# Nine-tap convolution and value product of an image kernel: three taps by diagonal matmuls on TensorE, half of one row's head sums on GpSimd

### What does this kernel compute?

```python
# layer 0: attention over the 8 heads of one pixel
scores = einsum('bnhwd,bmhwd->bnmhw', Q, K) / hd ** 0.5
attn = softmax(scores, axis=2)
a = einsum('bnmhw,bmhwd->bnhwd', attn, V)       # sum over m, 8 heads of 8
x_attn = a @ W_O
...
# layer 1: filters made from the spectrum
fgn_in = concatenate([mag, phase], axis=1)
local = hardswish(dwconv3(conv1x1(fgn_in, fgn_l1_w), fgn_dw_w))   # 3x3, each channel alone
gate = sigmoid(conv1x1(mean(local), fgn_gc_w, fgn_gc_b))
filters = conv1x1(local * gate, fgn_head_w, fgn_head_b)
```

### What does the change do?

In attention GpSimd adds, for row 0 of each chunk, the products of heads 4 to 7 to those of heads 0 to 3 (512 numbers for each partition), after it has made the products of row 1; TensorE then transposes four slices of that row and not eight. In the convolution TensorE makes the taps 3, 4 and 5 of every group by matmuls with diagonal weights into PSUM, and VectorE adds that bank once. GpSimd makes the three diagonal matrices at the start of the stage of each image. TensorE's order is local(0), local(1), row_taps(0), local(2), row_taps(1) and so on.

```diff
+        PAIRED_ROW = 0
 ...
                     pe.wait_ge(s_pv_products, im * (NCH * RPC) + RPC * c + r + 1)
-                    for m in range(NH):
+                    if r == PAIRED_ROW:
+                        pe.wait_ge(s_pv_paired, im * NCH + c + 1)
+                    for m in range(NH // 2 if r == PAIRED_ROW else NH):
                         i = pe.matmul(bank(BANK_SUM, W, r * W), pvv[:, r, m], IDN, ...
 ...
+                pairs = PV[(u - 2) % 2].rearrange("p (h m r c) -> p h r m c", h=2, r=RPC, m=NH // 2)[:, :, PAIRED_ROW]
                 for r in range(RPC):
                     pool.tensor_tensor(pv[:, r], ...
+                    if r == PAIRED_ROW + 1:
+                        pool.wait_ge(s_pv_products, im * (NCH * RPC) + RPC * c + PAIRED_ROW + 1)
+                        pool.tensor_tensor(pairs[:, 0], pairs[:, 0], pairs[:, 1], ALU.add).then_inc(s_pv_paired, 1)
 ...
+            def row_taps(g):
+                pe.wait_ge(s_local_copied, im * NC1 + g + 1)
+                if g >= 2:
+                    pe.wait_ge(s_dw_taps, dw_count(im, g - 2))
+                n = (CUT[g + 1] - CUT[g]) * QY
+                for j, t in enumerate(ON_PE):
+                    i = pe.matmul(bank(3 + g % 2, n), DIAG[:, j * P:(j + 1) * P], dw_src(g, t), start=(j == 0),
+                                  stop=(j == len(ON_PE) - 1))
+                i.then_inc(s_pe_taps, 1)
+            local(0)
+            pe.wait_ge(s_diag_made, (im + 1) * len(ON_PE))
+            for g in range(1, NC1):
+                local(g)
+                row_taps(g - 1)
+            row_taps(NC1 - 1)
 ...
-        N_DVE = T9 - len(HELPED)
+        ON_PE = (3, 4, 5)
+        DIAG = area(25088, len(ON_PE) * P)
+        FIRST_DVE = (0, 1, 2) + HELPED
+        LATER_DVE = (0, 1, 2)
+        N_FIRST, N_DVE = len(FIRST_DVE) + 1, len(LATER_DVE) + 1
 ...
-                for t in range(T9 if g == 0 else N_DVE):
+                for n, t in enumerate(FIRST_DVE if g == 0 else LATER_DVE):
 ...
+                dve.wait_ge(s_pe_taps, im * NC1 + g + 1)
+                dve.wait_ge(s_dw_taps, dw_count(im, g, (N_FIRST if g == 0 else N_DVE) - 1))
+                dve.tensor_tensor(cut(AC, g), cut(AC, g), bank(3 + g % 2, (CUT[g + 1] - CUT[g]) * QY),
+                                  ALU.add).then_inc(s_dw_taps, 1)
 ...
+            pool.wait_ge(s_spectrum_padded[0], (im + 1) * 64)
+            for j, t in enumerate(ON_PE):
+                pool.tensor_tensor(DIAG[:, j * P:(j + 1) * P], IDN, DW[:, t:t + 1].broadcast_to([P, P]),
+                                   ALU.mult).then_inc(s_diag_made, 1)
```

More of the change, by code:

```diff
@@ L196, in build @@
         s_q_copied = sem("s_q_copied")
+        s_pv_paired = sem("s_pv_paired")
         s_qk_pool = sem("s_qk_pool")
@@ L237, in build @@
         s_taps_paired = sem("s_taps_paired")
+        s_pe_taps = sem("s_pe_taps")
+        s_diag_made = sem("s_diag_made")
         s_taps_summed = sem("s_taps_summed")
@@ L752, in c_pe, with local @@
             pe.wait_ge(s_half_tan, (im + 1) * NB2)
-            for g in range(NC1):
+            def local(g):
                 if g < NP:
@@ L780, in dw_count @@
         def dw_count(im, g, n=None):
-            each = T9 + (NC1 - 1) * N_DVE
+            each = N_FIRST + (NC1 - 1) * N_DVE
             if g == 0:
-                return im * each + (T9 if n is None else n)
-            return im * each + T9 + (g - 1) * N_DVE + (N_DVE if n is None else n)
+                return im * each + (N_FIRST if n is None else n)
+            return im * each + N_FIRST + (g - 1) * N_DVE + (N_DVE if n is None else n)
         def c_act(act, im):
@@ L828, in c_dve @@
                 out_ = a3[:, CUT[g]:CUT[g + 1]]
-                for t in range(T9 if g == 0 else N_DVE):
+                for n, t in enumerate(FIRST_DVE if g == 0 else LATER_DVE):
                     w = DW[:, t:t + 1]
-                    if t == 0 and g == 0:
+                    if n == 0 and g == 0:
                         dve.tensor_scalar(out_, dw_src(g, t), w, None, ALU.mult).then_inc(s_dw_taps, 1)
                         continue
-                    if t == 0:
+                    if n == 0:
                         dve.wait_ge(s_taps_summed, im * (NC1 - 1) + g)
@@ L837, in c_dve @@
                     else:
-                        dve.wait_ge(s_dw_taps, dw_count(im, g, t))
+                        dve.wait_ge(s_dw_taps, dw_count(im, g, n))
                         acc = out_
```

### What does the profiler show before the change?

How to read it: one execution, slowest core, us unless ns; L and a number is a source line. 1 busy time by engine, 2 the same in 40 slices (tenths; PEclk the granted TensorE clock), 3 DMA queues, 4 the chain that set the end, 5 groups by cost and what they waited for, 6 DMA issues and landing times.

```text
span 25999.8 us, 417659 instructions
## 1 busy us (share of the span) xinstructions
PE 22362.5 (86%) x126340; PEld 17215.7 (66%) x126340; DVE 18617.9 (72%) x22541; ACT 16031.6 (62%) x31745; POOL 15408.6 (59%) x7633
## 2 busy tenths in 40 slices
PE   7898888988889888898888988889888898888888
PEld 6566666666666666666666666666666666666666
DVE  7677776777767777677676676766767667676676
ACT  6565665656656566565665656656566665666656
POOL 6565565655656656566565665655656556566565
PEclk9999999999999999999999999999999999999999
DMA  1111111111111111111111111111111111101111
GB/s 22 38 26 38 25 25 38 26 38 25 25 38 26 38 25 25 38 26 38 25 26 37 27 38 27 25 36 27 38 29 23 36 27 38 31 21 36 29 36 31
DMA packets 952915, 796.01 MB, mean 31 GB/s; under 512 B 70450, under 2 KB 861138, under 8 KB 951604
## 3 DMA queue, kind: packets, MB, share of 16 engines
q1 hardware_dynamic: 951668, 780.04, 13.5%
HBM read 138.57 MB, written 134.22 MB: 10 GB/s over the span
## 4 chain that ended last, share of the span: by engine, by line
PE 45%; DVE 23%; ACT 9%; issue 9%; DMA 5%; SPq 4%; DVEq 2%; POOL 2%; ACTq 0%; POOLq 0%
DVE arena L953 6%; PE ps L369 5%; DVE parts L947 5%; DMA arena<-arena 4%; PE ps L1146 3%; PE ps L337 3%; SPq L1341 3%; DVE ps L500 3%; PE ps L384 2%; PE ps L621 2%; PE ps L1030 2%; PE ps L1190 2%; PE ps L1032 2%; PE ps L420 2%; PE ps L913 2%
## 5 line engine op out<-in xcount | busy, mean ns | idle before, releaser
L993 POOL TENSOR_TENSOR arena<-arena 128x1152 f32<-128x1152 f32 x2080 | 5638.8, 2747 | 558.6 <-ACT arena L981 532.3
L1314 POOL TENSOR_TENSOR parts<-arena,vectors 64x520 fp32r<-64x520 f32 x2048 | 2894.8, 1413 | 3827.8 <-ACT parts L1204 3748.5
L581 POOL TENSOR_TENSOR arena<-arena 128x1024 f32<-128x1024 f32 x2048 | 3975.5, 1976 | 146.7 <-DVE arena L533 146.7
L981 ACT ACTIVATE arena<-ps 128x512 f32<-128x512 f32 (+1 forms) x6240 | 2779.0, 528 | 1640.3 <-DVE arena L953 1268.8
L569 POOL TENSOR_TENSOR arena<-arena 128x1024 f32<-128x1024 f32 x1024 | 2394.2, 2360 | 2064.7 <-ACT arena L447 1804.1
L947 DVE TENSOR_REDUCE parts<-ps 128x128 fp32r<-128x1152 f32 x2080 | 2849.0, 1370 | 379.2 <-PE ps L913 376.2
L913 PE MATMUL ps<-parts 128*128 128x128 f32 x18720 | 2772.9, 294 | 312.3 <-ACT parts L963 299.1
L953 DVE TENSOR_REDUCE arena<-arena 128x128 f32<-128x1152 f32 x2080 | 2842.4, 1367 | 1.0
L1146 PE MATMUL ps<-parts,w_conv 128*128 128x512 f32 x9216 | 2755.3, 445 | 7.6 <-DVE parts L1264 7.6
L913 PEld LDWEIGHTS ps<-parts 128*128 128x128 f32 x18720 | 2490.1, 199 | 343.7 <-ACT parts L963 301.8
L929 PE MATMUL ps<-tables,arena 128*128 128x128 f32 x18720 | 2420.7, 275 | 78.4 <-POOL arena L993 78.4
(11 more groups left out here) (172 smaller groups left out, 48930.5 us busy)
## 6 DMA issues: line engine op xcount, KB each, us to landing
arena<-arena SPq DMA_DIRECT2D x2048, 128.0 KB, 2.5
x_chan<-x_dram SPq DMA_DIRECT2D x512, 256.0 KB, 4.3
out_dram<-x_chan SPq DMA_DIRECT2D x512, 256.0 KB, 3.9
arena<-arena SPq DMA_DIRECT2D x384, 152.0 KB
arena<-arena SPq DMA_DIRECT2D x128, 384.0 KB, 8.4
arena<-arena SPq DMA_DIRECT2D x384, 108.0 KB, 2.7
arena<-arena SPq DMA_DIRECT2D x64, 512.0 KB, 5.1
arena<-arena SPq DMA_DIRECT2D x64, 480.0 KB, 7.1
```

What stands on the lines that cost most here:

```text
L581: pool.tensor_tensor(pv[:, r], pb[:, r].unsqueeze(4).broadcast_to(shape), v[:, r].unsqueeze(2).broadcast_to(shape), ALU.mult).then_inc(s_p ...
L981: act.activation(e[:, t0:t0 + n_taps], l[:, t0:t0 + n_taps], ACT.Exp).then_inc(s_filt_exp, 1)
L993: pool.tensor_tensor(d, e, win, ALU.mult).then_inc(s_filt_products, 1)
L1314: pool.tensor_tensor(lay3(XW2[mu % 2], XPW)[part_], x_rows, vec_of("unit")[part_].unsqueeze(2).broadcast_to([C, 4, XPW]), ALU.mult).then_i ...
```

### What were the times without the change?

| | |
|---|---|
| median of 3 executions | 25974.48 us (25974.03 to 25987.92) |
| profiled execution, own time | 26001.89 us |
| its span in the profile | 25999.8 us |
| TensorE matmul busy | 22362.5 us, 86% |
| VectorE busy | 18617.9 us, 72% |
| ScalarE busy | 16031.6 us, 62% |
| GpSimd busy | 15408.6 us, 59% |
| four steady attention steps (56.21 us): TensorE, VectorE, ScalarE, GpSimd busy | 56.19, 51.98, 46.65, 49.66 us |
| convolution stage of one image (60.00 us): the same | 18.93, 37.18, 20.10, 16.33 us |

### What was predicted before the run?

It took GpSimd (13.85 us) to bound the new attention step and TensorE (5.1 us per group) the convolution; attention nothing plus convolution 32 x 2.7 = 86 us off 25974 gave 25890 us, range 25780 to 26000.

### What happened to the run time?

Change in run time: -0.51%.

The changed kernel takes 25854.26 us (median of 5 executions, 25841.35 to 25859.95), against 25987.92 us for the kernel before in 5 executions beside it (25974.03 to 25995.24). The ratio is 0.9949, with a 95% interval of 0.9938 to 0.9960: 134 us less. The profiled execution of it took 25855.16 us.

A forecast was written before the change was run, and what follows sets the result against it.

The forecast's parts named there:

- TensorE sets the attention step, and four transposes of 0.11 us are worth 0.44 us.: Steady attention: TensorE is busy 56.19 of 56.21 us, so four transposes fewer save 0.44 us of a 14.05 us step.
- GpSimd's sum takes 1.4 us and makes GpSimd the bound at 13.85 us.: Steady attention: the 512-element sum, scaled from 1.13 us for 416, lifts GpSimd from 12.46 to 13.85 us, above TensorE's 13.6.
- Fill and drain take back what the steady steps gain, so attention counts as nothing.: Attention's fill and drain: 1.4 us more on a step or two cancels the steady steps' 2 us per image.
- In the convolution VectorE's taps paced the stage, TensorE's pace of 5.1 us per group takes over, and the moves start 2.7 us earlier.: Convolution: VectorE saves about 1.4 us per group, TensorE's 5.1 us replaces 6.1, and moves start 2.7 us earlier per image.
- The gain of the convolution arrives in full.: Convolution into total time: all 2.7 us per image count, 32 x 2.7 = 86 us off 25974.

### Why was the prediction right in direction and range, and wrong about attention?

The prediction was 25890 us, 86 us less than before, with a range that held the measured 25854.26 us, and it gave the whole gain to the convolution. Measured were 134 us less, and only about half of them come from there: with the attention part alone the kernel took 25894.9 us, 88 us less than before; with the convolution part alone 25911.61 us, 71 us less. That the range held is owed to its width: a gain as large as the convolution's was missing from the sum. The main cause of the outcome is therefore double: TensorE's step in attention became shorter, from 13.91 to 13.64 us in the mean of eleven steady steps of each image, and the convolution stage reached its moves 2.9 us earlier.

- *TensorE sets the attention step, and four transposes of 0.11 us are worth 0.44 us.* Right about the bound: with the four transposes gone and no sum on GpSimd, the steady step was 13.64 us, the same as with the sum. Too large as a size: 0.27 us came in the mean, with the sum and without it. On the chain of waits of one step the other 0.17 us stand in the matmul behind the shortened row, which took 1.03 us where it had taken 0.86; why it does was not tried.
- *GpSimd's sum takes 1.4 us and makes GpSimd the bound at 13.85 us.* Wrong in size. The instruction took 1.28 us and held GpSimd for 1.23 us, so GpSimd needs 13.6 us, which is what TensorE needs as well. The two end together. The row of 416 elements that it was scaled from took 1.13 us; another sum of that size took 1.07 us in the same stage, which scales to 1.32, and the start of the new sum overlaps the instruction ahead of it.
- *Fill and drain take back what the steady steps gain, so attention counts as nothing.* This is the step that failed. The first four steps took 52.4 us before and after. In the drain the sum does stand on the chain, with 1.27 us, and GpSimd ends its last products 1.2 us later relative to its last step; but from there to the next stage it is 1.26 us shorter (31.43 us to 30.17). So attention kept its 11 x 0.27 = 3.0 us per image, less 0.2. The drain does charge for the sum, but less than was predicted: with the four transposes saved, leaving the sum out made the drain 0.67 us shorter per image and the kernel 22 us faster (25872.72 us against 25894.9), where the prediction had 2 us per image for fill and drain. It is not the saved transposes that pay for the sum there: with the sum put in and all 32 transposes kept, the stretch behind the last products was shorter still, 29.72 us, and the kernel took 25953.76 us against 25980.28.
- *In the convolution VectorE's taps paced the stage, TensorE's pace of 5.1 us per group takes over, and the moves start 2.7 us earlier.* Right in its mechanism: the chain of waits runs along TensorE's 1x1 convolution and its new taps at 3.00 + 2.10 us per group, and the first move starts 2.9 us earlier. The size is partly luck. From one group's pair sums to the next it took 5.84 us before, not 6.1, and takes 5.09 us now, so three groups give 2.2 us and not 3; another 0.55 us came between the last pair sums and the first move (6.90 us to 6.35), which the prediction did not count. With the three taps left out altogether GpSimd's low parts start 2.7 us earlier still, so their work is the new limit.
- *The gain of the convolution arrives in full.* Not quite: 0.91 us per image, 29 us in all, go back in the filter loop, for a reason that the prediction did not have.

That reason is TensorE's clock. The windows view gives a stretch, its length, busy us and instructions of TensorE's matmuls, its weight loads, VectorE, ScalarE and GpSimd, then the granted clock, the share of DMA and GB/s. It shows the filter loop of one image of the kernel before, 12.5 us after its first matmul, and then two stretches of an image of the kernel after, 12 and 16 us after its first; this image is one of the seven in which the clock came back latest.

```profile
13417.00:13421.00 4.00, 4.00 (x33) 3.91 (x31) 3.11 (x4) 2.55 (x10) 2.74 (x1) 0.90 0.00 0
```

```profile
2054.50:2058.50 4.00, 4.00 (x22) 4.00 (x21) 2.10 (x3) 1.74 (x6) 3.01 (x2) 0.50 0.00 0
2058.50:2063.50 5.00, 5.00 (x28) 4.72 (x28) 3.37 (x4) 2.38 (x7) 2.72 (x1) 0.65 0.00 0
```

In both kernels TensorE enters the loop at the lower of its two levels, a granted clock of 0.50, after some 10 us without work. In the first it rises during the stretch shown; in the second the full clock comes about 6 us later, counted from the first matmul of the loop, and TensorE, busy all the while, does 22 matmuls in 4 us and not 33. Summed over the first 25 us of the loop, the half clock lasted 13.7 us in the mean before and 15.8 us after. Half of the 2 us more is the 1 us that the loop grew, and from image to image the length of the loop follows this time almost exactly (correlation over 0.999 in both kernels). The convolution part alone has it too (0.6 us), the attention part alone hardly (0.2 us), and leaving the taps out, with no new matmul in the stage, does not remove it (0.7 us): a loss of this size needs no diagonal matmul.

What the traces show is that the loop starts earlier and the clock mostly does not follow. Counted from the first matmul of the convolution stage, the loop began at 49.65 us before and at 46.79 us after. The full clock came at 62.7 to 63.6 us in 30 of the 32 images before (at 69.6 us in the other two); after, it came at 59.1 to 60.3 us in 9 images, at 62.5 to 63.1 us in 16 and at 66.0 to 66.4 us in 7. So in 23 of 32 images it came about when it had come before, or later, although the loop had begun 2.9 us earlier. With the taps left out it came at 59.3 to 60.1 us in all images, the loop having begun at 44.46 us. The times near 66 us are seen only with the diagonal matmuls in the stage, where the granted clock also fell later, some 32 us after the stage's first matmul against 22 us without them. Why the clock comes back when it does, and what part these matmuls have in it, was not tried.

The clock also belongs to the drain of attention. In one image of each kernel, before and then after, the stretch from the end of the last transposes to the transform had this granted clock (same columns):

```profile
13257.79:13287.09 29.30, 17.91 (x43) 6.52 (x41) 5.97 (x8) 19.85 (x29) 0.00 (x0) 0.78 0.00 1
```

```profile
13194.26:13223.03 28.77, 17.39 (x42) 6.00 (x41) 5.97 (x8) 19.82 (x29) 0.00 (x0) 0.83 0.00 1
```

Over all images, from GpSimd's last query products to the transform, TensorE was at the lower level for 13.2 us before and 10.3 us after, for 12.4 us with the transposes saved and no sum, and for 9.3 us with the sum alone and all transposes kept. This goes with the shorter end of the drain in both kernels that have the sum; that it causes it was not shown apart.

The size of the new sum can be estimated in another way. The Trainium skill, GPSIMD Engine Reference, section 3.1 (elementwise, side by side), gives 4497 ns for an f32 addition of 2,048 elements on GpSimd; a quarter of that is an estimate of 1.12 us. This case's trace agrees within 15%, with 1.28 us for 512.

### What carries over to other kernels?

Before a pipeline's fill and drain are charged with an added instruction, follow what the next engine does after it, and price it by a run without it: here 1.27 us on the chain of the drain cost the kernel 0.67 us per image, and put in with nothing else changed it cost nothing that showed. An engine with 1.6 us of idle time in a 14 us step can take 1.2 us of work from the bound, and the step then falls until the two meet; price the added instruction from several rows of its kind (here 1.07 and 1.13 us for the same size). A stage that ends earlier may hand on less than it gained when the next one starts at a lower clock.

### What did the runs show of the hardware?

GpSimd's additions slow VectorE where both read two operands from SBUF. In the timeline of the kernel after, VectorE's three taps of a group take 2.03 us with GpSimd nearly idle, and 4.20 us (for 448 elements, not 416) beside GpSimd's low parts:

```profile
13308.80 2.03 DVE L871 SCALAR_TENSOR_TENSOR arena<-arena,w_dw 128x416 f32<-128x416 f32 x3 [0.95 <-POOL arena L902]
...
13319.23 3.79 POOL L905 TENSOR_TENSOR arena<-arena 128x384 f32<-128x384 f32 x3
13319.30 4.20 DVE L871 SCALAR_TENSOR_TENSOR arena<-arena,w_dw 128x448 f32<-128x448 f32 x3 [1.01 <-POOL arena L902]
```

In attention the new sum runs beside VectorE's long reduction, which has one operand, and that keeps its mean of 4420 ns before and after. The Trainium skill, GPSIMD Engine Reference, Key points, says that GpSimd shares its SBUF interfaces with VectorE, with contention for instructions of VectorE that have two SBUF inputs. The trace agrees: about twice the time with two inputs, no change with one.
